# A straight order of work for each engine in an attention head, and P.V in two halves

### What does this kernel compute?

```python
q = (x @ Wq).reshape(B, T, H, D)
k = (x @ Wk).reshape(B, T, H, D)
v = (x @ Wv).reshape(B, T, H, D)
q = rmsnorm(q, q_rms_w)
k = rmsnorm(k, k_rms_w)
...
scores = jnp.einsum('bthd,bshd->bhts', q, k) * scale + bias[None]
scores = jnp.where(causal[None, None], scores, -jnp.inf)
attn = jax.nn.softmax(scores, axis=-1)
y = jnp.einsum('bhts,bshd->bhtd', attn, v)
y = rmsnorm(y, subln_w)
y = y.transpose(0, 2, 1, 3).reshape(B, T, H * D)
return y @ Wproj
...
x = x + 0.5 * _L0_ffn_ref(_layernorm(x, axis=-1), ...)
x = x + _L0_attn_ref(_layernorm(x, axis=-1), ...)
x = x + 0.5 * _L0_ffn_ref(_layernorm(x, axis=-1), ...)
```

### Which lines change?

P^T of a head is kept whole, in 36 blocks, and P.V goes by halves of the query blocks with up to 512 moving columns. Scores of more than four key blocks are split evenly in two instead of 4 and the rest. Each engine gets one straight list of operations for a head in place of the 8 steps; the second half's q/k scaling moves into the next iteration, and so do the scores of query block 1. The last head has lists of its own on all engines. The LayerNorm inputs of the second FFN get buffers of their own, and some router temporaries share another tile.

```diff
 
-        PAIR_AT = [8, 0, 8, 0]
-        pT_hi = sb("pT_hi", [P, 14, 2 * P], F32R)
-        pT_lo = sb("pT_lo", [P, 14, 2 * P], F32R)
+        NB = TB * (TB + 1) // 2
+        pT_hi = sb("pT_hi", [P, NB, P], F32R)
+        pT_lo = sb("pT_lo", [P, NB, P], F32R)
...
+        def score_at(t):
+
+            return 0 if t < HB else (2 * BANK - P * (t + 1)) // 2
+
...
 
             return 2 + 4 * i + pos
 
-        def pair_part(pT, t, b0, nb):
-
-            at = PAIR_AT[t // 2] + b0
-            return pT[:, at:at + nb, (t % 2) * P:(t % 2 + 1) * P]
+        def chunk_part(pT, t, c):
+
+            if t < HB:
+                first, step, n = t + 1, HB + 1, t + 1
+            elif c == 0:
+                first, step, n = NB - HB * HB + t - HB, HB, HB
+            else:
+                first, step, n = (HB + 1) * (TB - 1 - t), HB + 2, t - HB + 1
+            return pT[:, first:first + step * (n - 1) + 1:step, :]
+
+        def block_at(t, c, nb, b):
+
+            return nb - 1 - b if c else b
+
+        def moving_part(pT, half, s):
+
+            if half == 0:
+                first, n = (HB + 2) * s + 1, HB - s
+            elif s < HB:
+                first, n = NB - HB * HB + HB * s, HB
+            else:
+                first, n = (HB + 1) * (TB - 1 - s), TB - s
+            return pT[:, first:first + n, :].rearrange("p b k -> p (b k)")
 
...
             with engine.Fori(1, H // 2 - 1) as it:
                 body(2 * it, it, 0)
                 body(2 * it + 1, it, 1)
-            for i in (H - 2, H - 1, H):
-                body(i, i // 2, i % 2)
...
+            def y_square(h, half):
+                act.wait_ge(s_pv, 2 * h + half + 1)
                 need(act, s_yq, 2 * (h - 1) + half + 1)
                 act.activation(ysq[:, half_columns(half)], ps[:, Y_BANK[half], :], ACT.Square).then_inc(s_ysq, 1)
...
+            exp(LAST, LAST_PAR, 7)
+            pt_hi(LAST, 6, 1)
+            pt_hi(LAST, 7, 0)
+            y_rsqrt(LAST, 0, half_blocks(0))
+            split_wp(LAST, LAST_PAR, H // 2 - 1)
+            pt_hi(LAST, 7, 1)
+            y_square(LAST, 1)
+            y_hi(LAST, 1)
             norm_factors(4)
             row_shifts(4)
+            y_rsqrt(LAST, 1, half_blocks(1))
+            act.wait_ge(s_vlo, H)
             normalise(4)
             norm_factors(5)
...
+            pt_lo(LAST, 7, 0)
+            y_lo(LAST, 0)
+            add_projection(BEFORE, 2)
+            add_projection(BEFORE, 3)
+            y_eps(LAST, LAST_PAR, 1, (1,))
+            pt_lo(LAST, 7, 1)
+            add_projection(LAST, 0)
+            add_projection(LAST, 1)
+            dve.wait_ge(s_pjadd, 4 * H - 2)
+            norm_stats(4)
+            y_quads(LAST, 1)
+            y_lo(LAST, 1)
+            y_norm(LAST, 1, (1,))
+            add_projection(LAST, 2)
+            add_projection(LAST, 3)
...
                     pe.wait_ge(s_xlo, xuse(i, QB) + 1)
                 need(pe, s_ttr, TB * i + t)
                 q = slice(t * P, (t + 1) * P)
-                for c0 in range(0, t + 1, 4):
-                    k = slice(c0 * P, min(t + 1, c0 + 4) * P)
+                keys = P * (t + 1)
+                at = score_at(t)
+                pieces = ((0, keys),) if t < HB else ((0, keys // 2), (keys // 2, keys))
+                for k0, k1 in pieces:
                     for n, (a, b) in enumerate(((qT_hi, kT_hi), (qT_hi, kT_lo), (qT_lo, kT_hi))):
-                        last = pe.matmul(scores[:, k], a[:, par, q], b[:, par, k], start=n == 0, stop=n == 2)
+                        last = pe.matmul(scores[:, at + k0:at + k1], a[:, par, q], b[:, par, k0:k1],
+                                         start=n == 0, stop=n == 2)
                 last.then_inc(s_scored, 1)
 
...
-            def values(i, par, u, part, has_next=True):
-
-                if part == 0:
-                    if u == 0:
+            def transpose_p(i, t, c=0):
+                if c == 0:
+                    pe.wait_ge(s_exp, TB * i + t + 1)
+                b0, nb = CHUNKS[t][c]
+                need(pe, s_ptlo, NCH * i + FIRST[t] + c - 1)
+                for b in range(nb):
+                    to = block_at(t, c, nb, b)
+                    last = pe.transpose(ps[:, PT_BANK + (FIRST[t] + c) % 2, to * P:(to + 1) * P],
+                                        srow[:, (ROW_AT[t] + b0 + b) * P:(ROW_AT[t] + b0 + b + 1) * P], ident[:, :])
+                last.then_inc(s_pt, 1)
+
+            def values(i, par, half, blocks):
+
+                last_head = isinstance(i, int) and i == LAST
+                if blocks[0] == 0:
+                    if half == 0:
                         pe.wait_ge(s_vlo, i + 1)
-                        pe.wait_ge(s_xlo, xuse(i, QB) + 1)
-                    if u == 2:
-
-                        pe.wait_ge(s_xlo, xuse(i, QA) + 1 if has_next else xuse(i, QB) + 1)
-                        need(pe, s_yt, i)
-                    t = 2 * u + 1
-                    pe.wait_ge(s_ptlo, NCH * i + FIRST[t] + len(CHUNKS[t]))
-                blocks = 2 * u + 2
-                for s in range(part * (u + 1), (part + 1) * (u + 1)):
-                    first = P if s == blocks - 1 else 0
-                    out_ = ps[:, Y_BANK[u // 2], (u % 2) * 2 * P + first:(u % 2 + 1) * 2 * P]
+                        pe.wait_ge(s_xlo, xuse(i, QB if last_head else KA) + 1)
+                    elif last_head:
+                        pe.wait_ge(s_yt, i + 1)
+                    else:
+                        pe.wait_ge(s_xlo, xuse(i, QA) + 1)
+                    pe.wait_ge(s_ptlo, NCH * i + FIRST[HB * (half + 1) - 1] + 1)
+                end = HB * (half + 1)
+                for s in blocks:
+                    if s == HB:
+                        pe.wait_ge(s_ptlo, NCH * (i + 1))
+                    out_ = ps[:, Y_BANK[half], max(0, s - HB * half) * P:]
                     for m, (a, b) in enumerate(((v_hi, pT_hi), (v_hi, pT_lo), (v_lo, pT_hi))):
-                        last = pe.matmul(out_, a[:, par, s, :], b[:, PAIR_AT[u] + s, first:],
-                                         start=s == 0 and m == 0, stop=s == blocks - 1 and m == 2,
+                        last = pe.matmul(out_, a[:, par, s, :], moving_part(b, half, s),
+                                         start=s == 0 and m == 0, stop=s == end - 1 and m == 2,
                                          skip_group_check=True)
-                if u % 2 and part:
+                if blocks[-1] == end - 1:
                     last.then_inc(s_pv, 1)
 
-            def sum_squares(h, halves, last_head):
-
-                if not last_head:
-                    pe.wait_ge(s_ylo, 2 * (h + 1))
...
                 last.then_inc(s_pj, 1)
 
             def body(i, it, par):
-                att, nxt, prev, after = parts(i)
-                n = i + 1
-                for t in range(TB):
-                    if att:
-                        transpose_p(i, t)
-                    if att and t < TB - 2:
-                        score(i, par, t + 2)
-                    if nxt and t < HB:
-                        project_qkv(n, 2 * t)
-                    if att and t < 2:
-                        if t == 0:
-                            need(pe, s_ylo, 2 * (i - 1) + 1)
-                        transpose_half(xuse(i, (KB, QB)[t]), 1, s_qkn, 2 * i + 2, qk_blocks(1, 1 - t))
-                    if nxt and t in qk_steps(att):
-                        if prev and t == 4:
-                            pe.wait_ge(s_yt, i)
-                        which = qk_steps(att).index(t)
-                        transpose_half(xuse(i, (KA, QA)[which]) if att else 0, qk_bank(att, which), s_qkn, 2 * n + 1,
-                                       qk_blocks(0, 1 - which))
-                    if nxt and t == 7:
-                        score(n, 1 - par, 1)
-                    if prev and not att and t == 2:
-                        sum_squares(i - 1, (0,), True)
-                    if prev:
-                        for q in projections_at(att, t):
-                            project_y(i - 1, q, TB * n + 7 if nxt else TB * H - 1 if att else None)
-                    if nxt and t == 6:
-                        score(n, 1 - par, 0)
-                    if prev and t < 2:
-                        values(i - 1, 1 - par, 3, t)
-                    if att and t > 1:
-                        values(i, par, (t - 2) // 2, t % 2, nxt)
-                    if nxt and t < HB:
-                        project_qkv(n, 2 * t + 1)
-                    if prev and t == 3:
-                        sum_squares(i - 1, (0, 1) if att else (1,), not att)
+                now, prev, after = parts(i)
+                n, nxt = i + 1, 1 - par
+                project_qkv(n, 0)
+                project_qkv(n, 1)
+                if now:
+                    score(i, par, 1)
+                project_qkv(n, 2)
+                if now:
+                    transpose_p(i, 0)
+                if prev:
+                    values(i - 1, nxt, 1, (2,))
```

(258 more changed lines are left out.)

335 lines of the change are left out of this document (162 added, 173 removed).

### What did one profiled run look like?

How to read it: one execution, slowest core, us unless ns; L and a number is a source line. 1 busy time by engine, 2 the same in 40 slices (tenths; PEclk the granted TensorE clock), 3 DMA queues, 4 the chain that set the end, 5 groups by cost and what they waited for, 6 DMA issues and landing times.

```text
span 741.8 us, 13684 instructions
## 1 busy us (share of the span) xinstructions
PE 690.3 (93%) x4526; PEld 634.0 (85%) x4526; DVE 522.9 (70%) x1240; ACT 456.1 (61%) x1024; POOL 249.5 (34%) x155
## 2 busy tenths in 40 slices
PE   3999986999999999999999999999999998599997
PEld 2788876889999989999998999989999987468886
DVE  7866774567685857768586776867768596876665
ACT  5434364677676776767677685867767675443332
POOL 6401005345353543445345343543545330200000
PEclk9899997999999999999999999999999999989999
DMA  6100000000100000000000000000000000100000
GB/s 192 58 1 21 1 1 21 1 22 8 30 23 8 23 7 21 22 13 21 7 21 7 21 28 7 21 7 21 7 7 0 8 1 1 46 0 1 1 29 28
DMA packets 11391, 14.22 MB, mean 19 GB/s; under 512 B 1528, under 2 KB 8792, under 8 KB 11360
## 3 DMA queue, kind: packets, MB, share of 16 engines
q1 hardware_dynamic: 11360, 13.82, 6.1%
HBM read 12.72 MB, written 1.05 MB: 19 GB/s over the span
## 4 chain that ended last, share of the span: by engine, by line
PE 68%; DVE 11%; issue 11%; ACT 9%; POOL 1%; DVEq 1%; ACTq 0%; POOLq 0%
PE ps L1159 14%; PE ps L1191 12%; PE ps L1056 11%; PE ps L1140 10%; PE ps L1104 6%; PE ps L1169 5%; PE ps L1228 4%; PE ps L1209 3%; DVE pT_lo L909 2%; DVE y_q L936 2%; ACT pT_hi L598 1%; ACT ysq L620 1%; PE ps L1092 1%; PE ps L1035 1%; ACT qkv L592 1%
## 5 line engine op out<-in xcount | busy, mean ns | idle before, releaser
L909 DVE TENSOR_TENSOR pT_lo<-ps,pT_hi 128x512 fp32r<-128x512 f32 (+1 forms) x192 | 101.4, 549 | 82.5 <-ACT pT_hi L598 82.5
L585 ACT ACTIVATE srow<-srow,neg_max 128x128 f32<-128x128 f32 (+7 forms) x128 | 99.2, 775 | 58.4 <-DVE neg_max L898 58.3
L422 POOL TENSOR_TENSOR sq<-qkv 128x1024 f32<-128x1024 f32 x32 | 60.6, 1894 | 212.8 <-ACT qkv L592 212.8
L1140 PE MATMUL ps<-kT,qT_hi 128*128 128x512 f32 (+3 forms) x384 | 111.1, 371 | 13.0 <-DVE neg_max L898 9.9
L592 ACT ACTIVATE qkv<-ps 128x384 f32<-128x384 f32 x128 | 62.5, 489 | 80.1 <-PE ps L1159 78.1
L898 DVE CUSTOM_DVE_ANT_0 srow<-ps,alibi 128x128 f32<-128x128 f32 (+7 forms) x128 | 96.3, 753 | 1.8 <-issue 1.5
L598 ACT ACTIVATE pT_hi<-ps 128x512 fp32r<-128x512 f32 (+1 forms) x192 | 86.0, 482 | 10.0 <-PE ps L1169 10.0
L1159 PE MATMUL ps<-w_hi,xT_hi 128*128 128x384 f32 x256 | 90.3, 353 | 1.4 <-DVE xT_lo L731 1.4
L1191 PE MATMUL ps<-pT_hi,v_hi 128*128 128x256 f32 x320 | 90.1, 282 | 1.5 <-DVE pT_lo L909 1.5
L1191 PE MATMUL ps<-pT_lo,v_hi 128*128 128x256 f32 x320 | 89.9, 281 | 0.0
L1191 PE MATMUL ps<-pT_hi,v_lo 128*128 128x256 f32 x320 | 89.8, 280 | 0.0
(11 more groups left out here) (152 smaller groups left out, 1716.5 us busy)
## 6 DMA issues: line engine op xcount, KB each, us to landing
raw<-w_qkv SPq DMA_DIRECT2D x16, 384.0 KB, 3.0
raw<-w_proj SPq DMA_DIRECT2D x16, 128.0 KB, 2.0
raw<-w_down SPq DMA_DIRECT2D x2, 768.0 KB, 6.7
x<-x_in SPq DMA_DIRECT2D x2, 512.0 KB, 4.0
out<-x SPq DMA_DIRECT2D x2, 512.0 KB, 2.9
srow<-w_up_a SPq DMA_DIRECT2D x1, 792.0 KB, 5.4
alibi<-w_up_b SPq DMA_DIRECT2D x1, 792.0 KB, 7.0
raw<-w_down SPq DMA_DIRECT2D x2, 24.0 KB, 6.9
```

The costliest lines, as they stand in the source:

```text
L422: pool.tensor_tensor(sq[:, :, :], qk, qk, ALU.mult).then_inc(s_sq, 1)
L585: act.activation(row, row, ACT.Exp, bias=neg_max[:, par, t:t + 1], scale=-1.0, accum_out=row_sum[:, par, t:t + 1]).then_inc(s_exp, 1)
L909: dve.tensor_tensor(pair_part(pT_lo, t, b0, nb), chunk_bank(t, c, nb), pair_part(pT_hi, t, b0, nb).bitcast(F32), ALU.subtract).then_inc(s_ ...
L1140: last = pe.matmul(scores[:, k], a[:, par, q], b[:, par, k], start=n == 0, stop=n == 2)
```

### How long did it take before?

| what | value |
|---|---|
| median of 3 runs | 745.0 us (742.82 to 746.52) |
| the profiled execution, its own time | 743.57 us |
| span of the profile | 741.8 us |
| TensorE matmuls (PE) | 690.3 us busy, 93% |
| VectorE (DVE) | 522.9 us, 70% |
| ScalarE (ACT) | 456.1 us, 61% |
| GpSimd (POOL) | 249.5 us, 34% |
| chain that ended last | PE 68%, DVE 11%, issue 11%, ACT 9% |

### Did it help?

Run time went down by 4.3%.

The changed kernel takes 712.67 us (median of four runs, 711.85 to 712.73); beside it the kernel before took 744.29 us. The ratio is 0.957, with a 95% interval of 0.9543 to 0.9597: about 32 us faster, where 14 were forecast.

A forecast was written before the change was run, and what follows sets the result against it. The prediction took TensorE to bound the kernel in the sixteen heads. From 745 us it took 8 us for the heads (0.5 us in each of 16) and 6 us for the last head, giving 731 us, range 721 to 741.

The forecast's parts named there:

- That TensorE bounds the kernel: In the sixteen heads, TensorE is the bound: busy 31.38 us of a 32 us steady stretch, VectorE 23.16, ScalarE 22.87.
- The price of the wider matmuls: In each head, wider P.V matmuls save 0.39 us and the even split of long scores some 0.1 us.
- a tenth or two of the 0.62 us: In each head, the hand-laid order may win back or lose this much of the 0.62 us that TensorE stands still.
- its 6 us: In the last head, its own lists save half of TensorE's 12 us idle, as less follows the final P.V.
- The way to the slower side: In each head, VectorE or ScalarE feeds TensorE late, 1.3 us more: 21 us, ending at 752; slower by over 0.5%: 0.08.

### Why was the prediction too small, point by point?

**The main cause of the outcome is the order of work, which took away TensorE's waiting for other engines.** With every matmul cut to its old width and only the order and lists new, the kernel took 722.26 us against 745.44 before: 23.2 us from the order, with the whole P^T, the halves of P.V and the LayerNorm buffers that came with it. The widths brought the other 9.6 us, down to 712.67. (The two add up to 32.8 us and not to 31.6, because the kernel before took 745.44 us beside the one run and 744.29 beside the other.) In the traces, 13 steady heads each became 1.20 us shorter by the order (31.95 to 30.75 us, 15.6 us in all). The stretch from the last head's first scores to the second FFN became 7.9 us shorter (54.80 to 46.86) and the start 2.9 us longer, because about 3 us of work moved from the one to the other; together they won 5.0 us. That is 20.6 us of span, where the timed medians differ by 23.2.

**That TensorE bounds the kernel was right.** Its share of the chain rose to 85%, and a wait put into its list is lost: with one projection block moved one place ahead the same instructions took 726.26 us, 13.6 more.

**The price of the wider matmuls was right.** Forecast were 0.39 us per head for P.V, by the distances from start to start, and 0.1 us for the scores, together 8 us in 16 heads. With P.V cut to 256 columns again a head took 0.43 us more and the kernel 719.36 us; with the scores cut too, 0.54 us more and 722.26 us. The Trainium skill, "TensorE: Matmul & The Clock Gate", section "Back-to-back issue gap", has an isolated gap of N / 2.4 + 2.5 ns, 216 ns at 512 columns, and a sustained spacing of about 131 ns there. The rows of this kernel's steady heads, at a granted clock of 1.00, show 0.23 us at 512 columns (0.12 at 256), near the first and nowhere near the second.

**The step that failed is the sentence that the order "may win back or lose a tenth or two of the 0.62 us" that TensorE stood still in a head.** Where this allowed for 0.2 us at most, the order alone won 1.20 us per head at the old widths, 15.6 us in 13 steady heads. The term was mis-sized twice over. The wait was not 0.62 us: from start to start the groups of five and six transposes took 1.16 and 1.00 us, where the same groups take 0.46 and 0.57 in the changed kernel, a wait of 1.13 us; idle time starts only where a matmul's record ends. And not a tenth or two of it was won, but all that these groups show; the profile has TensorE busy for 32.00 us of a steady stretch of 32. The Trainium skill, "Perfetto Trace Analysis", section "Identifying the Most-Contended Engine", says that matmul busy time does not tell how far TensorE is from its limit; the trace agrees, since 31.38 us busy of 32 left 0.62 us idle where 1.13 us were waited. The reason it gives, that pipelined instructions look smaller in the trace, is not what the rows show: the record of 256 columns takes 0.28 us with starts 0.12 us apart.

**Why the old order waited.** Scores of one block go into the banks that VectorE must have read for the block before. In steps 4 to 7 of the old pattern no projection of the next head was left for TensorE (all eight blocks were spent in steps 0 to 3), and VectorE stood 2.17 us in front of ScalarE's square of y, with three operations more, before it took the minimum. Moving VectorE's minima forward in the old kernel removed those waits and still won only 5 us (740.36): the next transposes began to wait, with 31.58 us per head. The new list keeps projection blocks 4 to 7 between the later scores; taking one of them, 1.14 us, from its place made three transposes and the wait behind them last 1.08 us instead of 0.25.

**The last head came out near its 6 us, but not for the reason given.** Forecast was half of 12 us of idle time, because less work would follow the final P.V. The stretch from the last head's first scores to the second FFN became 10.9 us shorter (54.80 to 43.86 us), but about 3 us of that is work that now stands ahead of those scores; so some 8 us were won, 5 at the old widths. TensorE's idle time there fell from 11.96 to 8.23 us, by 3.7 us and not by 6, so that the sum came near is partly luck. The reason was wrong: with the first half's projections, additions and row statistics put back behind the final P.V the kernel took 713.18 us, 0.5 more. From the last head's first to its last scores it took 24.5 us before and 16.7 after, and the 3 us of moved work are only part of that. With a step-like order in the last head alone the kernel took 726.94 us, 14.3 more. The order of that head matters, then, but how its gain divides between the lists, the widths, the LayerNorm's separate buffers and the granted clock (0.91 before, 0.96 after) stays open.

**The way to the slower side did not occur.** It had VectorE or ScalarE feed TensorE late by 1.3 us more per head; the waits in front of scores shrank instead. The start did become 2.7 us longer up to the third head's first scores (2.9 at the old widths), but that is the same work, about 3 us, that moved ahead of a head's first scores.

### What carries over to other kernels?

On an engine whose records overlap, measure waiting from start to start: compare a group with the same group elsewhere, since short waits hide under the records and long ones look shorter by the overlap. In a cycle of scores, minimum and scores again through one buffer, what counts is how much independent work the bound engine's list holds between two turns; save such work (here the next head's projections) for the steps where the helping engines are fullest. Mending one engine's list by itself may only move the wait to the next buffer: it won 5 of 23 us here. And where a change moves the operation at which a trace is cut into stretches, count the matmuls on both sides before comparing: here 3 us of work had crossed the cut.

### What was not expected of the hardware?

A group of transposes costs the matmul behind it some time. A 384-column matmul takes 0.26 us to the next start behind transposes and 0.17 behind its own kind; for 256 columns it is 0.20 and 0.12. In the changed kernel:

```profile
411.30 0.49 PE L1337 MATMUL ps<-ident,srow 128*128 128x128 f32 x3
411.55 0.42 PE L1325 MATMUL ps<-w_hi,xT_hi 128*128 128x384 f32 x1
411.81 0.34 PE L1325 MATMUL ps<-w_lo,xT_hi 128*128 128x384 f32 x1
411.98 0.33 PE L1325 MATMUL ps<-w_hi,xT_lo 128*128 128x384 f32 x1
```

There are a dozen such switches in a head, before and after the change alike, so they moved between operations (the projection's 8.58 to 8.86 us, for one) and changed little in the sum.

A matmul of 128 columns mostly costs more than a quarter of one of 512: in a row of them starts lie 0.06 to 0.12 us apart, against 0.23. By these distances part of the 0.54 us per head that the widths are worth should lie in P.V's having six matmuls of 128 columns in a head instead of twelve; no run shows that part alone.
